# Bonds products in four PE column groups, and second-attention projections placed one step earlier

**Profile.** How to read it: one execution, slowest core, us unless ns; L and a number is a source line. 1 busy time by engine, 2 the same in 40 slices (tenths; PEclk the granted TensorE clock), 3 DMA queues, 4 the chain that set the end, 5 groups by cost and what they waited for, 6 DMA issues and landing times. The chain is left out here.

```text
span 4007.4 us, 96204 instructions
## 1 busy us (share of the span) xinstructions
PE 3463.6 (86%) x40498; PEld 2399.0 (60%) x40498; DVE 2608.8 (65%) x4494; ACT 1963.6 (49%) x3525; POOL 1266.1 (32%) x842
## 2 busy tenths in 40 slices
PE   7566797999999997789959668999999979999996
PEld 4545665777777775732323345666666656666674
DVE  5124484666666666288877777888888857665563
ACT  1122344555555553468861235656666654255552
POOL 1101204555555553400021236666666621000000
PEclk9577898999999998899978889999999998699997
DMA  1021401000000002700000211111111101000000
GB/s 40 5 70 58 146 1 38 2 9 2 9 1 1 1 1 57 255 6 1 1 5 1 61 63 35 52 53 36 52 53 38 30 15 48 9 19 11 11 1 11
DMA packets 88726, 131.40 MB, mean 33 GB/s; under 512 B 18450, under 2 KB 60106, under 8 KB 87532
## 3 DMA queue, kind: packets, MB, share of 16 engines
q1 hardware_dynamic: 85292, 119.03, 10.4%
q0 software_dynamic: 3008, 6.23, 0.4%
HBM read 86.63 MB, written 10.94 MB: 24 GB/s over the span
## 5 line engine op out<-in xcount | busy, mean ns | idle before, releaser
L2773 POOL TENSOR_TENSOR wide_probs<-wide_probs,wide_factor 128x1024 f32<-128x1024 f32 x128 | 239.6, 1893 | 311.1 <-ACT wide_factor L2734 311.1
L2280 ACT ACTIVATE narrow_probsT<-narrow_ps_t 128x512 f32<-128x512 f32 (+1 forms) x448 | 233.0, 566 | 207.8 <-PE narrow_ps_t L2184 205.4
L175 POOL TENSOR_TENSOR model_Y<-model_Y,model_X 128x512 f32<-128x512 f32 x12 | 15.2, 1269 | 996.4 <-POOLq L66 996.4
L2730 ACT ACTIVATE wide_probs<-wide_ps_s,wide_nm 128x1024 f32<-128x1024 f32 (+1 forms) x256 | 237.2, 926 | 172.6 <-DVE wide_nm L2815 152.9
L3185 PE MATMUL bonds_ps<-bonds_act_of,bonds_out 128*32 128x448 f32 (+3 forms) x1024 | 280.9, 568 | 25.1 <-ACT bonds_rows L3168 18.6
L2184 PE MATMUL narrow_ps_t<-narrow_Q,second_KQ 32*128 32x256 f32 (+1 forms) x1664 | 291.9, 410 | 3.0 <-ACT narrow_probsT L2280 2.8
L2335 DVE TENSOR_REDUCE narrow_part<-narrow_ps_s 128x1 f32<-128x512 f32 x384 | 236.1, 683 | 85.6 <-PE narrow_ps_s L2167 85.6
L2810 DVE TENSOR_REDUCE wide_nm<-wide_ps_s 128x1 f32<-128x1024 f32 x128 | 156.0, 1219 | 195.3 <-PE wide_ps_s L2616 195.3
L3919 POOL TENSOR_TENSOR local_turn<-local_turn 128x1024 f32<-128x1024 f32 x96 | 226.7, 2368 | 156.1 <-DVE local_turn L3977 155.4
L2167 PE MATMUL narrow_ps_s<-second_KQ 32*128 32x512 f32 x768 | 255.8, 674 | 18.2 <-issue 16.0
L3134 DVE TENSOR_TENSOR bonds_strain<-peri_in_moved 128x1664 f32<-128x1664 f32 (+3 forms) x128 | 257.4, 2086 | 5.4 <-ACT bonds_act_of L3157 4.4
(11 more groups left out here) (643 smaller groups left out, 8358.8 us busy)
## 6 DMA issues: line engine op xcount, KB each, us to landing
moe_w<-in_L_ffn_w SPq DMA_DIRECT2D x62, 512.0 KB
local_V<-local_V SPq DMA_DIRECT2D x96, 128.0 KB
e_wqkv<-in_L_ffn_qkv SPq DMA_DIRECT2D x6, 1536.0 KB, 6.8
local_V<-local_V SPq DMA_DIRECT2D x144, 64.0 KB
context_rows<-in_ctx SPq DMA_DIRECT2D x8, 768.0 KB
e_keys<-in_ctx_T SPq DMA_DIRECT2D x6, 800.5 KB, 4.8
e_source<-in_ctx_T SPq DMA_DIRECT2D x4, 800.5 KB, 4.5
second_source<-in_ctx_T SPq DMA_DIRECT2D x4, 800.5 KB, 5.2
```

Source lines behind the costliest of these rows:

```text
L2280: act.activation(probsT[0:high, c % PROBS, h, 0:wide], bank[0:high, 0:wide], ACT.Exp).then_inc(t_taken_act.sem, 1)
L2730: act.activation(probs[:, n % 2, h, lo:hi], ps_s[h][:, 0:hi - lo], ACT.Exp, bias=nm[:, n % 2, h, 2 * half:2 * half + 1], scale=1.0, accum_ ...
L2773: pool.tensor_tensor(v, v, factor[:, n // 4 % 2, j:j + 1].broadcast_to([P, CUT]), ALU.mult).then_inc(lowered[i].sem, 1)
```

**Timings so far.**

- time, median of 3 runs: 4004.06 us (4003.64 to 4008.41)
- the profiled execution: its own time, its span: 4009.42 us, 4007.4 us
- granted clock of PE, mean: 0.907
- PE busy: 3463.6 us (86%)
- weight loads: 2399.0 us (60%)
- DVE busy: 2608.8 us (65%)
- ACT busy: 1963.6 us (49%)
- POOL busy: 1266.1 us (32%)

**Reference program.**

```
logits[t, j, h] = sum_f w_bond[h, f] * gelu(moved[t + j - 63, f] - moved[t, f] + pos[j, f])
damage[t, j, h] = sum_f w_dmg[h, f]  * gelu(moved'[t + j - 63, f] - moved'[t, f] + b_dmg[f])
```

```python
h = _mha(x, x, x, Wq1, bq1, Wk1, bk1, Wv1, bv1, Wo1, bo1, causal=True)
out = _mha(h, encoder_k, encoder_v, Wq2, bq2, Wk2, bk2, Wv2, bv2, Wo2, bo2, causal=False)
```

**Patch.** In the bonds stage the column group is chosen by the product (k, half), and c chooses the PSUM bank instead: each of 4 banks now holds the four products of one c, one above the other. The copies to `rows` go by c, the 16 transposes go to a new layout of `ps_t`, and the store of a block becomes four copies of 512 elements in place of two of 1024. In the second attention the projections of the next batch are placed N = 28 positions, one step, earlier in the plan.

```diff
                 for n in range(len(project_units) if s else 0):
-                    put(N * s - (8 * (len(project_units) - n) + 12), 7, "project", s, n)
+                    put(N * (s - 1) - (8 * (len(project_units) - n) + 12), 7, "project", s, n)
...
-        rows = place.sbuf("rows", [P, 2, B, T])
-        ps = place.psum("ps", [P, 2, 2, BANK])
-        ps_t = place.psum("ps_t", [P, 2, NT, P])
+        rows = place.sbuf("rows", [P, 4, 2, T])
+        ps = place.psum("ps", [P, 4, BANK])
+        ps_t = place.psum("ps_t", [P, 2 * TB, 4, 2, 2, JB // 4, 8])
...
                     for k, where in enumerate((logits, damage)):
-                        ins = dve.tensor_copy(where[:, :, jb * JB:(jb + 1) * JB, g * 8:(g + 1) * 8],
-                                              ps_t[:, k, :, :].rearrange("p t (j h) -> p t j h", h=8))
+                        for half in range(2):
+                            to = where[:, 4 * half:4 * half + 4, jb * JB:(jb + 1) * JB, g * 8:(g + 1) * 8]
+                            ins = dve.tensor_copy(to.rearrange("p t (c r) h -> p t c r h", c=4), ps_t[:, :, :, k, half, :, :])
...
-                    for k in range(2):
-                        for half in range(2):
-                            ins = act.activation(rows[:, k, 2 * half:2 * half + 2, t0:T],
-                                                 ps[:, k, half, 0:2 * (T - t0)].rearrange("p (b t) -> p b t", b=2), ACT.Copy)
+                    for c in range(4):
+                        ins = act.activation(rows[:, c, :, t0:T], ps[:, c, 0:2 * (T - t0)].rearrange("p (b t) -> p b t", b=2), ACT.Copy)
...
                     for k in range(2):
                         for half in range(2):
-                            mm = pe.matmul(ps[32 * c:32 * c + 32, k, half, 0:2 * (T - t0)], out4[:, k, p, :],
+                            part = 32 * (2 * k + half)
+                            mm = pe.matmul(ps[part:part + 32, c, 0:2 * (T - t0)], out4[:, k, p, :],
                                            act_of[:, i % ACTS, k, 2 * half:2 * half + 2, t0:T], start=(p == 0), stop=(p == 3),
                                            skip_group_check=True)
...
-                    for k in range(2):
-                        for t in range(NT):
-                            mm = pe.transpose(ps_t[:, k, t, :], rows[:, k, t // TB, (t % TB) * P:(t % TB + 1) * P], m.ident[:, :])
+                    for t in range(2 * TB):
+                        for c in range(4):
+                            mm = pe.transpose(ps_t[:, t, c].rearrange("p k f r h -> p (k f r h)"), rows[:, c, t // TB, (t % TB) * P:(t % TB + 1) * P],
+                                              m.ident[:, :])
```

**Forecast.** The prediction took ACT and DVE to set the bonds stage's pace, with PE adding stops there and standing idle for key copies in the second attention. 4004 - 22 (bonds) - 24 (attention) = 3958 us, range 3940 to 3980.

**Effect.** New time over old: 0.988, so faster.

Four executions of the changed kernel took 3946.82, 3946.92, 3961.74 and 3975.88 us, median 3954.33 us, against 4004.11 us before: a ratio of 0.988, 95% interval 0.984 to 0.993. The predicted time was 3958 us. The profiled execution took 3946.92 us with a span of 3945.1 us, 62 us under the span before; so the trace shows more of a gain than the medians, which are 50 us apart.

A forecast was written before the change was run, and what follows sets the result against it.

The forecast's parts named there:

- That DVE and ACT set the pace of the bonds stage and PE only adds stops: Bonds stage: ACT and DVE have 270 and 277 us of work in about 315 us; PE adds stops at block borders.
- the bonds term: Bonds stage: 11 of ACT's 12.7 us buffer wait and 11 of its 30.4 us strain wait go, 22 us in all.
- the shift of the transposes: Bonds stage, after each block border: the transposes start about 3 us earlier.
- The bound: Bonds stage: DVE's own 277 us of work forbid a gain of more than about 35 us.
- The estimate of a unit at 0.85 us: Bonds stage, PE: a unit falls from 2.1 to 0.85 us, scaled from the attention's products in four column groups.
- the strongest way to the other side: PE clock 0.50 in bonds, transposes twice as long, earlier projections displace scores: 4005 us; within 0.2% 0.04, slower 0.02.
- The attention term: Double layer's second attention: 16 us of PE stops and 8 us of half speed after them go, 24 us in all.
- the half clock behind them: Second attention: half speed of PE costs about 2.7 us after each of three stops, 8 us in all.
- The sum: Whole kernel: 4004 less 22 us (bonds) and 24 us (attention) gives 3958 us.

**Why the prediction was right, and which term was too small.**

**The outcome and its cause.** The change took the time from 4004.1 to 3954.3 us. Its main cause is the bonds stage, which went from 324.5 to 290.0 us because the time of PE (TensorE) for a unit fell from 2.08 to 0.96 us. (A unit is one of the stage's 128 steps: DVE subtracts, ACT applies two gelus, PE multiplies; 16 units are a block.) The sums of a block are then transposed 4.5 us sooner after each of the seven block borders, and the stops that a late PE imposed on DVE and ACT mostly vanish. The second attention gave 25.9 us more. With each half alone the kernel took 3973.2 us (bonds) and 3984.6 us (projections) beside 4013.5 us, and each half moved only its own stage.

**That DVE and ACT set the pace of the bonds stage and PE only adds stops** was right, and it was not obvious: PE was busy 298 us of the 324.5. It was tested by leaving the column groups as they were and giving slack instead, a store three units later and a fourth activation buffer: 284.7 us with no faster PE. Had PE's rate been the limit, that stage could not have got shorter. And with PE's work doubled in the changed kernel, by products with weights of zero, the stops came back and the stage took 312.1 us.

**The size of the bonds term** was the part that was off: 22 us forecast, 34.5 measured. The step that was mis-sized is the shift of the transposes: about 3 us sooner after each of seven borders, shared out as 11 us of ACT's 12.7 us of waiting for a free buffer and 11 us of its 30.4 us of waiting for strain. They came 4.5 us sooner, 31.8 us over seven. Of the same waits 12.7 and 18.5 us went; over the whole stage ACT's waits fell by 33.5 us (46.2 to 12.7), and the tail from the start of the last subtraction to the end of the stage shrank by 1.6 us (15.6 to 14.0). The prediction did not say how its 3 us came about. At borders of the kernel before with full clock behind the stop the shift was 3.7 to 4.2 us; at the three where PE came out of its stop at a lower granted clock, which the prediction did not reckon with, it was 4.9 to 5.7 us, and two of them can be priced, 1.7 and 1.5 us. By an estimate from these, the low clock of the kernel before is about 5 of the 31.8 us.

**The bound**, DVE's own 277 us in a stage of about 315 us and so at most about 35 us of gain, was not a bound. The stage took 324.5 us to the end of its last store, and with a later store and a fourth buffer it gained 39.8 us. That the change came within a microsecond of 35 has no reason that the runs show.

**The estimate of a unit at 0.85 us**, from the attention's products in four column groups, came to 0.96 us, a factor of 2.2 against 2.08 us. The Trainium skill (TensorE: Matmul & The Clock Gate, Part 3) lists a factor of 2.38 for three column tiles of 32; the trace agrees in kind, with 2.2 for four. That the shared column group is what made a unit slow is borne out by this: the same products in four groups took less than half the time.

**The low clock in the bonds stage**, the strongest way to the other side, did come, but did not cost what was feared. The clock fell to 0.80 from 0.96 and some units took 1.72 us. That is still under the 1.96 us that DVE needs to subtract a unit of that size, and the transposes took 1.97 us at all seven borders, as before; only the last 16, at the stage's end, took 3.67 us (2.90 before). With slack added the stage took 284.7 us at a clock of 0.98 and 284.8 us at 0.77.

**The attention term**, 24 us forecast, came to 25.9. The 16 us of stops went, and the half clock behind them cost 11.8 us rather than 8, measured by filling the stops with idle transposes: the waiting stayed, the clock held 1.00, and the stretch fell from 437.4 to 425.6 us. The two make 27.8 us; the profiled execution gained 1.9 less, about 1.5 of it, by an estimate, because the stage began with a lower clock (0.55 against 0.60 in its first 35 us). The traces of one kernel differ in this: in another trace of the changed kernel the clock there was 0.60 and the gain 27.3 us.

**The sum** was right within 4 us, with luck in it. The terms add up to 46 us, the two stages gained 60.4 us in the profiled execution, and the median of the times fell by 50 us, since two of the four executions took 15 and 29 us longer than the fastest. On another chip the medians were 73 us apart. One trace showed such a loss at work: 30 us in an unchanged stage in which PE was fully busy at a clock of 0.50. That the same lies behind the longer executions of the changed kernel is suggested by their lower mean clock (0.892 against 0.899) and was not shown.

**What to carry to other kernels.**

Where three engines pass units through short rings and all are near their limit, look at the block borders first: a store placed later and one more buffer did here, with two numbers, what faster products did with a new layout, and each alone did a quarter of it. When sizing such a change, count from the trace when the awaited work starts at every border, and read the clock there, since borders of one kernel differ (10.4 to 13.1 us here). When a wait on a transfer stops PE, price the half clock behind it as well, here 3.9 us for each stop of 5.3 us. Before aiming at the last 5 us of a stage, see how far the executions of the unchanged kernel lie apart.

**What the runs showed that I had not expected.**

- Two kinds of slack are worth more together: 9.5 us and 9.7 us apart, 39.8 us together. With one of them alone ACT's waits only changed their kind (46.2 us in all before, 42.3 and 37.7 us with one, 13.4 us with both).
- In the kernel before, the clock fell behind three of the seven border stops of PE, and at the two that have a peer of the same size the transposes came 1.5 and 1.7 us later.
- Once the slack is there, PE's speed is worth nothing to the stage: 284.7 us with PE busy for 259 us, 284.8 us with 180 us.
- In the attention the clock fell behind stops of PE of 3.24, 2.52 and 2.78 us; transposes of the identity, 44 of them in 5.02 us, kept it at 1.00.
- Weight loads of four column groups overlap: 1024 loads of about 0.11 us each (about 113 us end to end) covered 25.6 us in the changed kernel and 84.6 us before.
- POOL, given 16 of 128 subtractions, slowed some of DVE's to 4.32 us, their mean from 2.08 to 2.45 us, and cost 16 us.
